# The FFN weight's tiles for the maximum are issued from ScalarE's queue instead of SyncE's

## The chip, the cores and the metric

One Trainium2 chip, all 8 cores, one launch. The metric is device time in microseconds of the slowest core. Each core has one half (1024 rows) of a batch's sequence of 2048; the K and V work is done for all 2048 rows on both cores of a pair.

## The reference

```python
xn = layernorm(x)                                  # x: (4, 2048, 2048) f32
Q = relu(xn @ Wq.T + bq) * decay;  K = relu(xn @ Wk.T + bk) * decay;  V = xn @ Wv.T + bv
KV = einsum('bhnd,bhne->bhde', K, V)               # 16 heads of 128
Z = 1 / (einsum('bhnd,bhd->bhn', Q, K.sum(n)) + 1e-6)
s = (einsum('bhnd,bhde->bhne', Q, KV) * Z) @ Wo.T + bo
f = (layernorm(xn) @ sign(weight).T) * max(abs(weight)) * gamma + beta
return x + s * silu(f)
```

## The kernel before

The program normalises and transposes x, makes Q, and then runs 32 blocks: four groups of heads with eight blocks each. A block makes K and V for two tiles of 128 rows by a seven-product scheme of 2 x 2 halves, whose sums and differences VectorE makes, and adds K^T V to an accumulator. Between the products of groups 1 to 3 TensorE does the attention numerators of the group before ("pairs"), and SyncE swaps each finished head with the next Q from DRAM.

The scalar max(abs(weight)) needs the whole FFN weight once: 32 loads of 512 KB go to two tiles, WM0 and WM1, and VectorE reduces each, two in a block (an "early" and a "late" one) in the last two blocks of group 0 and in blocks 1 to 7 of groups 1 and 2. A load into a WM tile waits until the reduction two before it is done. All these loads stand in SyncE's program between the exchanges and the loads of the denominators.

Of the kernel before, what the change touches and what calls it, by code (L numbers as in the profile page):

```python
# [18 lines left out]
TOWN = 1024  # L19
SEQ = 2048  # L20
KC = 16
TT = 16
NG = 4
NPB = 8
# [28 lines left out]
def build_program():  # L53
    nc = bass.Bass("TRN2", target_bir_lowering=False)
    ap = {}
# [20 lines left out]
    with ExitStack() as es:  # L76
        sem = {s: es.enter_context(nc.semaphore(s)) for s in SEMS}
        base = (nc.sbuf_base + 63) // 64 * 64

        def at(name, shape, dt, off):  # L80
            return nc.alloc_sbuf_tensor_at(name, list(shape), dt, offset=base + off)
# [20 lines left out]
        WM = [at(f"WM{i}", (128, TOWN), F32, WM_O + 4 * K1 * i) for i in range(2)]  # L102
# [172 lines left out]
        def maxes(g, b):  # L275

            if g == 0 and b >= 6:
                return 2 * b - 12, 2 * b - 11
            if 1 <= g < 3 and b:
                return 4 + 14 * (g - 1) + 2 * (b - 1), 5 + 14 * (g - 1) + 2 * (b - 1)  # L280
            return None, None

        def x2_chunks(g, b):

            return range(3 * b - 3, KC if b == 5 else 3 * b) if g == 3 and 1 <= b < 6 else ()
# [6 lines left out]
        def sync_prog(E):  # L292
# [6 lines left out]
            def load_bk(g):  # L299
                if g >= 2:  # L300
                    E.wait_ge(sem["c21"], NPB * (g - 1))
                E.dma_start(out=bkB[g % 2][:, :], in_=ap["bk_r"][0:1, g * 512:(g + 1) * 512].to_broadcast([128, 512])
                            ).then_inc(sem[f"bk{g % 2}_in"], 16)

            def load_bv(g):
                if g:
                    E.wait_ge(sem["kv_ev"], 5 * g)
                E.dma_start(out=bvB[:, :], in_=ap["bv_r"][0:1, g * 512:(g + 1) * 512].to_broadcast([128, 512])
                            ).then_inc(sem["bv_in"], 16)
# [14 lines left out]

            def load_max(i):

                if i >= 2:
                    E.wait_ge(sem["mx"], i - 1)
                else:
                    E.wait_ge(sem["xnd"], TT)  # L330
                E.dma_start(out=WM[i % 2][:, :],
                            in_=ap["ws"][i // 2 * 128:(i // 2 + 1) * 128, i % 2 * TOWN:(i % 2 + 1) * TOWN]
                            ).then_inc(sem[f"wm{i % 2}_in"], 16)

            def den_out(g):

                for tt in range(2):
                    E.wait_ge(sem["den_ev"], 2 * g + tt + 1)
                    E.dma_start(out=ap["dn"][4 * g:4 * g + 4, tt * 512:(tt + 1) * 512], in_=RB[tt][0:4, :]
                                ).then_inc(sem["dn_out"], 16)  # L340
                E.wait_ge(sem["dn_out"], 32 * (g + 1))
                if g:
                    E.wait_ge(sem["rc_out"], 16 * g)
                E.dma_start(out=dc[:, :], in_=ap["dn"][4 * g:4 * g + 4, :].rearrange("h (q j) -> (h q) j", j=32)
                            ).then_inc(sem["dc_in"], 16)

            def den_back(g):

                E.wait_ge(sem["dc_r"], g + 1)
                E.dma_start(out=ap["rc"][4 * g:4 * g + 4, :].rearrange("h (q j) -> (h q) j", j=32), in_=dc[:, :]  # L350
                            ).then_inc(sem["rc_out"], 16)
                E.wait_ge(sem["rc_out"], 16 * (g + 1))
                for a in range(8 * g, 8 * g + 3):
                    load_rb(a)
# [9 lines left out]
            def after_pairs(g, b):  # L364

                for a in pairs_in(g, b):
                    if a is not None and a % 8 + 3 < 8:
                        load_rb(a + 3)
                    if a is not None and a % 2 and a // 2 < 12:
                        swap_head(a // 2)  # L370

            def load_ws(w, b):
                E.dma_start(out=WS[w][:, :], in_=ap["ws"][(2 * b + w) * 128:(2 * b + w + 1) * 128, :]
                            ).then_inc(sem[f"ws{w}_in"], 16)
# [19 lines left out]
            load_max(1)  # L394
            for n in range(6, NKV):
                g, b = divmod(n, NPB)
                early, late = maxes(g, b)
                if g and b == 0:
                    if g >= 2:
                        after_pairs(g - 1, 7)  # L400
                    if g < 3:
                        load_bk(g + 1)
                    load_bv(g)
                if g and b == 1:
                    den_out(g - 1)
                if g and b == 2:
                    den_back(g - 1)
                if early is not None and early + 2 < 2 * KC:
                    load_max(early + 2)
                if g:  # L410
                    after_pairs(g, b - 1)
                if late is not None and late + 2 < 2 * KC:
                    load_max(late + 2)
                if g == 3 and b == 5:
                    E.wait_ge(sem["p4"], NPB * (NG - 1) + 4)
                    E.wait_ge(sem["x2"], KC)
                    load_ws(0, 0)
                    E.dma_start(out=WSX, in_=ap["ws"][128:256, :].rearrange("p (k c) -> p k c", c=256)
                                ).then_inc(sem["wsx_in"], 16)
# [110 lines left out]
        def act_prog(E):  # L530
# [7 lines left out]
            def normalise(i):  # L538
                E.wait_ge(sem["nm"], i + 1)
                if i >= 2:  # L540
                    E.wait_ge(sem["tr1"], i - 1)
                E.activation(out=xn[i % 2][:, :], in_=xf[i % NXF][:, :], func=AF.Identity,  # L542
                             scale=rstd[:, i:i + 1], bias=nmr[:, i:i + 1]).then_inc(sem["xnd"], 1)
# [14 lines left out]
            def k_relu(out, src, tile, name):  # L558
                E.activation(out=out[:, :], in_=src[:, :], func=AF.Relu,  # L559
                             scale=decf[:, tile:tile + 1]).then_inc(sem[name], 1)  # L560

            def relu_j(n):
                E.wait_ge(sem["c21"], n + 1)
                if n:
                    E.wait_ge(sem["kvj"], n)
                k_relu(KSj, Kt, 2 * (n % NPB) + 1, "krj")

            def x2_out(kc):
                E.wait_ge(sem["x2a"], kc + 1)
                E.activation(out=x2T[:, kc * TOWN:(kc + 1) * TOWN], in_=x2tmp[:, :], func=AF.Identity,  # L570
                             bias=cst[:, C_LNB + kc:C_LNB + kc + 1]).then_inc(sem["x2"], 1)

            def den_copy(g):

                for tt in range(2):
                    E.wait_ge(sem["den_mm"], 2 * g + tt + 1)
                    if g:
                        E.wait_ge(sem["at_o"], 8 * g)
                    E.copy(out=RB[tt][0:4, :], in_=pt[tt][0:4, :]).then_inc(sem["den_ev"], 1)
# [84 lines left out]
            for n in range(NKV):  # L664
                g, b = divmod(n, NPB)
                late = n < 4
                if g and b == 1:
                    den_copy(g - 1)
                if n:
                    relu_j(n - 1)  # L670
                if late:
                    normalise(8 + 2 * n)
                if n == NKV - 1:
                    sign2(0)
                kcs = x2_chunks(g, b)
                if kcs:
                    x2_out(kcs[0])
                E.wait_ge(sem["p5"], n + 1)
                if n:
                    E.wait_ge(sem["c22"], n)  # L680
                E.copy(out=E5[:, :], in_=BZ).then_inc(sem["ke5"], 1)
                if n == NKV - 1:
                    sign1(0)
                if late:
                    normalise(9 + 2 * n)
                if kcs:
                    x2_out(kcs[1])
                E.wait_ge(sem["p6"], n + 1)
                if n:
                    E.wait_ge(sem["c12"], n)  # L690
                E.copy(out=E2[:, :], in_=pm[n % 2][:, :]).then_inc(sem["ke2"], 1)  # L691
                E.wait_ge(sem["c11"], n + 1)
                if n:
                    E.wait_ge(sem["kvi"], n)
                k_relu(KSi, E1, 2 * b, "kri")
                for kc in kcs[2:]:
                    x2_out(kc)
                if late:
                    trans_out(8 + 2 * n)
                    if n < 3:  # L700
                        deviation(10 + 2 * n)
                        deviation(11 + 2 * n)
                    trans_out(9 + 2 * n)
# [36 lines left out]
            for n in range(NB):  # L740
                b = NB + n
# [855 lines left out]
```

## Time and profile before

| | |
|---|---|
| Time, median of 3 runs | 800.52 us (799.14 to 800.72) |
| Profiled execution, slowest of 8 cores | 798.8 us span (785.2 to 798.8 us) |
| TensorE busy | 746.9 us (94%) |
| VectorE busy | 498.2 us (62%) |
| ScalarE busy | 262.5 us (33%) |
| Chain that ended last | PE 75%, DMA 9%, DVE 8%, issue 5%, ACT 1% |
| WM loads | 32, 512 KB each, 5.7 us median to landing |
| Reductions of WM | 32, 1211 ns mean, 9.1 us of idle time before them |

Times in the profile are microseconds unless marked ns. PE is TensorE, DVE VectorE, ACT ScalarE, POOL GpSimd, SPq the queue that SyncE issues to. The chain is followed back from the last instruction to what released each step.

### The profile page before, as it was taken

How to read it: one execution, taken by the hardware profiler on the slowest of the kernel's cores; microseconds unless marked ns; L12 is line 12 of the kernel's file. 1: busy time of each engine (PE TensorE's matmuls, PEld its weight loads, DVE VectorE, ACT ScalarE, POOL GpSimd, SP SyncE). 2: the span in 40 equal slices, each digit the busy share in tenths (PEclk: the TensorE clock that was granted, in tenths of full speed). 3: DMA queues.
4: the chain of work that ended last, by engine and by line, in shares of the span. 5: the costliest groups of instructions: out<-in, count | busy, mean ns of one | idle time of the engine just before them, and what ended most of it. 6: DMA issues, size and time to landing. Idle time of an engine off the chain costs nothing.

```text
span 798.8 us, 12161 instructions; the slowest of 8 cores (785.2 to 798.8 us)
## 1 busy us (share of the span) xinstructions
PE 746.9 (94%) x3721; PEld 352.2 (44%) x3795; DVE 498.2 (62%) x742; ACT 262.5 (33%) x336; POOL 43.3 (5%) x90
## 2 busy tenths in 40 slices
PE   0699999999999999999999899999999999899896
PEld 0354444455544444444444344444444444344342
DVE  4540002898468757688667687787953434787776
ACT  3562212455411211112112112444356666311111
POOL 0021100000200000000100000000001002210000
PEclk9999999999999999999999999999999999999999
DMA  8999994550683288833696710121468975999952
GB/s 236 246 172 166 185 187 145 156 180 9 123 153 95 49 164 206 183 131 117 127 216 145 191 62 16 47 61 39 158 208 205 315 227 139 212 195 225 265 187 106
DMA packets 40525, 124.86 MB, mean 156 GB/s; under 512 B 5616, under 2 KB 6768, under 8 KB 36496
## 3 DMA queue, kind: packets, MB, share of 16 engines
q1 hardware_dynamic: 28944, 90.53, 35.9%
q0 software_dynamic: 11520, 33.56, 27.9%
q8 instruction: 34, 0.56, 0.3%
q14 instruction: 27, 0.22, 0.1%
HBM read 142.81 MB, written 14.81 MB: 197 GB/s over the span
## 4 chain that ended last, share of the span: by engine, by line
PE 75%; DMA 9%; DVE 8%; issue 5%; ACT 1%; SPq 1%; DVEq 0%; ACTq 0%
PE pm L1299 56%; PE pm L1248 14%; DMA yT<-outF 2%; DMA od<-QR 2%; PE kvp L1278 2%; PE pt L1235 2%; DVE m_E L829 2%; DVE XT L832 1%; DMA xf<-x 1%; DMA m_RB<-rc 1%; DMA WS<-ws 1%; DMA rc<-m_dc 1%; PE pt L1271 1%; PE pt L1260 1%; DVE m_bst L770 1%
## 5 line engine op out<-in xcount | busy, mean ns | idle before, releaser
L1299 PE MATMUL pm<-WR,SX 128*128 128x512 bf16 x498 | 120.4, 380 | 0.7
L1299 PE MATMUL pm<-WR,XT 128*128 128x512 bf16 x502 | 120.0, 379 | 0.6
L1299 PE MATMUL pm<-WT,SX 128*128 128x512 bf16 x501 | 119.5, 379 | 0.8
L1248 PE MATMUL pm<-XT,WQ 128*128 128x512 bf16 x500 | 112.7, 385 | 3.4 <-DVE XT L784 2.9
L829 DVE TENSOR_TENSOR m_E<-pm,m_E 128x512 f32<-128x512 f32 x80 | 55.1, 688 | 62.1 <-PE pm L1299 62.1
L559 ACT ACTIVATE m_KSj<-m_Kt,m_decf 128x512 bf16<-128x512 f32 x32 | 23.1, 722 | 195.9 <-DVE m_Kt L829 195.9
L1248 PEld LDWEIGHTS pm<-XT,WQ 128*128 128x128 bf16 x512 | 50.4, 99 | 63.9 <-issue 6.0
L1299 PEld LDWEIGHTS pm<-WR,SX 128*128 128x128 bf16 x512 | 50.1, 98 | 60.1 <-issue 1.1
L1299 PEld LDWEIGHTS pm<-WR,XT 128*128 128x128 bf16 x512 | 49.6, 98 | 59.7 <-issue 1.3
L1299 PEld LDWEIGHTS pm<-WT,SX 128*128 128x128 bf16 x512 | 48.4, 98 | 54.3 <-issue 2.4
L770 DVE BATCH_NORM_STATS2 m_bst<-xf 128x6 f32<-128x512 f32 x64 | 39.5, 680 | 47.9 <-DMA xf<-x 47.9
L1299 PE MATMUL pm<-WT,XT 128*128 128x512 bf16 x248 | 60.7, 384 | 3.0 <-DVE m_Vxj L829 2.6
L1299 PE MATMUL pm<-XT 128*128 128x512 bf16 x204 | 49.3, 384 | 6.0 <-DVE m_E L829 5.7
L1299 PE MATMUL pm<-x2T,XT 128*128 128x512 bf16 x189 | 43.7, 379 | 0.7 <-ACT m_E L727 0.6
L825 DVE TENSOR_REDUCE m_maxg<-WM 128x1 f32<-128x1024 f32 x32 | 38.7, 1211 | 9.1 <-DMA WM<-ws 9.0
L1299 PE MATMUL pm<-XT,SG 128*128 128x512 bf16 x188 | 43.2, 379 | 0.7 <-DVE m_E L829 0.5
L691 ACT COPY m_E<-pm 128x512 f32<-128x512 f32 x32 | 18.6, 581 | 71.0 <-PE pm L1299 71.0
L1235 PE MATMUL pt<-m_idb,xn 128*128 128x128 bf16 x224 | 19.0, 241 | 24.1 <-ACT xn L542 14.4
L829 DVE TENSOR_TENSOR m_Vxi<-pm,m_E 128x512 bf16<-128x512 f32 x32 | 22.1, 691 | 26.1 <-PE pm L1299 25.9
L555 ACT ACTIVATE QST<-pm,m_cst 128x512 bf16<-128x512 f32 x24 | 16.5, 686 | 62.1 <-PE pm L1248 62.1
L1299 PEld LDWEIGHTS pm<-WT,XT 128*128 128x128 bf16 x256 | 23.8, 98 | 26.3 <-issue 4.0
L542 ACT ACTIVATE xn<-xf,m_nmr,m_rstd 128x2048 bf16<-128x2048 f32 x16 | 33.5, 2091 | 5.8 <-DVE m_nmr L779 5.8
(137 smaller groups left out, 861.1 us busy)
## 6 DMA issues: line engine op xcount, KB each, us to landing
xf<-x SPq DMA_DIRECT2D x16, 1024.0 KB, 8.8
WM<-ws SPq DMA_DIRECT2D x32, 512.0 KB, 5.7
WS<-ws SPq DMA_DIRECT2D x15, 1024.0 KB, 6.6
WQ<-wq POOLq DMA_DIRECT2D x16, 512.0 KB, 19.3
WR<-wk POOLq DMA_DIRECT2D x16, 512.0 KB, 11.5
WR<-wv POOLq DMA_DIRECT2D x16, 512.0 KB, 14.2
m_RB<-rc SPq DMA_DIRECT2D x32, 256.0 KB, 7.5
xres<-xT SPq DMA_DIRECT2D x16, 512.0 KB, 11.8
```

The source lines that it names most:

```text
L542: E.activation(out=xn[i % 2][:, :], in_=xf[i % NXF][:, :], func=AF.Identity, scale=rstd[:, i:i + 1], bias=nmr[:, i:i + 1]).then_inc(sem["x ...
L555: E.activation(out=q_store(dq)[:, tt * 512:(tt + 1) * 512], in_=pm[u % 4][:, :], func=AF.Relu, bias=cst[:, C_BQ + dq:C_BQ + dq + 1]).then_ ...
L559: E.activation(out=out[:, :], in_=src[:, :], func=AF.Relu, scale=decf[:, tile:tile + 1]).then_inc(sem[name], 1)
L691: E.copy(out=E2[:, :], in_=pm[n % 2][:, :]).then_inc(sem["ke2"], 1)
L770: E.bn_stats(out=bst[i % 2][:, 6 * j:6 * j + 6], in_=xf[i % NXF][:, 512 * j:512 * (j + 1)]).then_inc(sem["bn"], 1)
L825: E.reduce_max(out=maxg[:, i:i + 1], in_=WM[i % 2][:, :], axis=AX.X, apply_absolute_value=True).then_inc(sem["mx"], 1)
L829: return E.tensor_tensor(out=out, in0=in0, in1=in1, op=ALU.add).then_inc(sem[name], 1)
L832: return E.tensor_tensor(out=out, in0=in0, in1=in1, op=ALU.subtract).then_inc(sem[name], 1)
L1235: E.transpose(out=ptb[half][:, k * 128:(k + 1) * 128], in_=xn[i % 2][:, (8 * half + k) * 128:(8 * half + k + 1) * 128], identity=idb[:, :])
L1248: m = E.matmul(out=pm[u % 4][:, :], lhsT=WQ[dq][:, kc * 128:(kc + 1) * 128], rhs=XT[:, kc * SEQ + tt * 512:kc * SEQ + (tt + 1) * 512], sta ...
L1278: m = E.matmul(out=kvp[:, i * 256:i * 256 + 129], lhsT=KS[:, i * 128:(i + 1) * 128], rhs=Vx[:, i * 129:(i + 1) * 129], start=(first and i ...
L1299: m = E.matmul(out=bank, lhsT=lhs(k), rhs=rhs(k), start=(first and k == 0), stop=(last and k == 7), skip_group_check=True)
```

## The change

WM0's and WM1's first loads stay on SyncE. The other thirty are issued by ScalarE: the early one after the copy of BZ into E5, and the late one after the activation that makes KSj, in the block after its reduction. SyncE's program no longer waits on the reductions.

```diff
@@ sync_prog
             def load_max(i):
-                if i >= 2:
-                    E.wait_ge(sem["mx"], i - 1)
-                else:
-                    E.wait_ge(sem["xnd"], TT)
+                E.wait_ge(sem["xnd"], TT)
                 E.dma_start(out=WM[i % 2][:, :],
                             in_=ap["ws"][i // 2 * 128:(i // 2 + 1) * 128, i % 2 * TOWN:(i % 2 + 1) * TOWN]
                             ).then_inc(sem[f"wm{i % 2}_in"], 16)
@@
             for n in range(6, NKV):
                 g, b = divmod(n, NPB)
-                early, late = maxes(g, b)
...
-                if early is not None and early + 2 < 2 * KC:
-                    load_max(early + 2)
                 if g:
                     after_pairs(g, b - 1)
-                if late is not None and late + 2 < 2 * KC:
-                    load_max(late + 2)
@@ act_prog
+            def load_max(i):
+
+                E.wait_ge(sem["mx"], i - 1)
+                E.dma_start(out=WM[i % 2][:, :],
+                            in_=ap["ws"][i // 2 * 128:(i // 2 + 1) * 128, i % 2 * TOWN:(i % 2 + 1) * TOWN]
+                            ).then_inc(sem[f"wm{i % 2}_in"], 16)
@@
                 if n:
                     relu_j(n - 1)
+                    before = maxes((n - 1) // NPB, (n - 1) % NPB)[1]
+                    if before is not None and before + 2 < 2 * KC:
+                        load_max(before + 2)
@@
                 if kcs:
                     x2_out(kcs[1])
+                early_max = maxes(g, b)[0]
+                if early_max is not None and early_max + 2 < 2 * KC:
+                    load_max(early_max + 2)
                 E.wait_ge(sem["p6"], n + 1)
```

## Rows read from the trace of the kernel before

**Rows 1.** The timeline, 428 to 478 us: start, us, engine, line, what, [idle before].

```profile
433.71 0.72 ACT L559 ACTIVATE m_KSj<-m_Kt,m_decf 128x512 bf16<-128x512 f32 x1 [7.20 <-DVE m_Kt L829]
...
446.30 0.72 ACT L559 ACTIVATE m_KSj<-m_Kt,m_decf 128x512 bf16<-128x512 f32 x1 [6.80 <-DVE m_Kt L829]
...
454.92 1.22 DVE L825 TENSOR_REDUCE m_maxg<-WM 128x1 f32<-128x1024 f32 x1 [5.10 <-DMA WM<-ws]
456.06 2.28 DVE L832 TENSOR_TENSOR WR<-WR,WR 128x4096 bf16<-128x4096 bf16 x1
...
459.09 0.40 PE L1278 MATMUL kvp<-m_Vxi,m_KSi 128*128 128x129 bf16 x4 [2.78 <-DVE m_Vxi L829]
460.29 2.93 PE L1299 MATMUL pm<-WT,XT 128*128 128x512 bf16 x8 [0.80 <-DVE m_Vxj L829]
```

**Rows 2.** Windows: us, busy us of each engine, PEclk, DMA share, GB/s.

```profile
440.00:475.00 35.00, 31.26 (x150) 14.31 (x152) 24.93 (x32) 5.03 (x8) 0.00 (x0) 0.95 0.54 139
```

**Rows 3.** Landing of WM's loads, 283 to 345 us.

```profile
DMA to landing us min/median/max: 4.5/6.7/13.2
```

## The prediction

> While the maxima are taken, TensorE sets the time: at 440 to 475 us it is busy for 31.26 of 35 us. A block of seven products takes about 12.6 us (KSj starts at 433.71 and at 446.30 us) [rows 1, 2].
>
> What the change removes: near 450 us a weight load stands behind a head's exchange in SyncE's program. VectorE stood 5.10 us before its maximum, and TensorE 2.78 and 0.80 us; the next product took 2.93 us, at a granted clock of 0.95 over the stretch [rows 1, 2]. With smaller waits of this kind I put the removable time at 5 to 7 us. Issuing falls to ScalarE, which is idle for 6.80 us and more before KSj [rows 1].
>
> What it adds: a late half's load no longer goes out when its maximum is done, about 8 us before the end of the block, but behind the next block's KSj (446.30 + 0.72 us). The late maximum wants the data at 449.8 us (454.92 - 5.10), under 3 us later. Landing took 4.5 to 13.2 us, with a median of 6.7 us, where other transfers ran [rows 1, 3]. So VectorE waits, and a loop arises: KSj, load, maximum 1.2, the two V adds, four more VectorE operations, Kt, and KSj again: 6.6 us plus the landing, against TensorE's 12.6 us. VectorE has some 1.5 us of slack, so landings over about 6.4 us for the first stop TensorE, and the block that also has WR's subtraction (2.28 us) [rows 1] stops with 4 us. Twelve blocks are of this kind; with 7 us for those under weight loads I get about 5 us a group beyond the slack, 10 us for two. Sum: 10 - 6 = +4 us.
>
> The strongest way to the other side: on a queue of its own a load lands in 4 to 5.5 us even beside the other transfers, the loop never binds, and only the removed waits count: about 795 us.
>
> I predict 804.5 us, between 794 and 820 us; faster 0.30, within 0.2% 0.11, slower 0.59.

## The result, and the profile after

The changed kernel takes 826.75 us (median of 4 runs, 822.79 to 828.25) against 799.83 us before (799.05 to 800.72): a ratio of 1.0311, 95% interval 1.0286 to 1.0336. It is slower, by more than the range of the prediction allowed. The profiled execution's slowest core spans 825.2 us and its fastest 809.4 us, against 798.8 and 785.2 us before, so every core became slower. Some executions of the kernel before and of one below ran with whole groups of cores at a lower granted clock and took 901 to 941 us; the medians and ratios of this document leave them out.

The groups of lines of the profile after that carry it (line, engine, operation, busy us, mean ns | idle time before, and what ended it), and its loads for the maximum:

```profile
L830 DVE TENSOR_REDUCE m_maxg<-WM 128x1 f32<-128x1024 f32 x32 | 38.8, 1214 | 55.2 <-DMA WM<-ws 55.2
...
WM<-ws ACTq DMA_DIRECT2D x30, 512.0 KB, 6.4
```

VectorE stands 55.2 us before the 32 reductions, where it stood 9.1 us before. The timeline after, of VectorE, has four long waits. Its last line is the reduction that answers to the stalled one in [rows 1], the thirtieth of the 32; its wait fell from 5.10 to 1.79 us:

```profile
290.57 0.69 DVE L834 TENSOR_TENSOR m_E<-pm,m_E 128x512 f32<-128x512 f32 x1 [1.03 <-PE pm L1304]
301.76 1.22 DVE L830 TENSOR_REDUCE m_maxg<-WM 128x1 f32<-128x1024 f32 x1 [10.51 <-DMA WM<-ws]
...
348.75 1.22 DVE L830 TENSOR_REDUCE m_maxg<-WM 128x1 f32<-128x1024 f32 x1 [9.54 <-DMA WM<-ws]
...
423.08 1.22 DVE L830 TENSOR_REDUCE m_maxg<-WM 128x1 f32<-128x1024 f32 x1 [10.82 <-DMA WM<-ws]
...
467.05 1.22 DVE L830 TENSOR_REDUCE m_maxg<-WM 128x1 f32<-128x1024 f32 x1 [7.45 <-DMA WM<-ws]
...
479.50 1.22 DVE L830 TENSOR_REDUCE m_maxg<-WM 128x1 f32<-128x1024 f32 x1 [1.79 <-DMA WM<-ws]
```

The four with long waits are late reductions. The same four wait 5.8 to 10.8 us on every one of the eight cores, and no other reduction waits more than 3.8 us on any. The timeline of ScalarE has the issues of the loads that they waited for (289.01 us is the early tile's load, right behind the late one):

```profile
288.03 0.33 ACTq L568 DMA_DIRECT2D WM<-ws  x1
289.01 0.33 ACTq L568 DMA_DIRECT2D WM<-ws  x1
...
335.93 0.34 ACTq L568 DMA_DIRECT2D WM<-ws  x1
...
409.03 0.33 ACTq L568 DMA_DIRECT2D WM<-ws  x1
...
456.33 0.33 ACTq L568 DMA_DIRECT2D WM<-ws  x1
```

From the issue to the start of the reduction it is 13.7, 12.8, 14.1 and 10.7 us (301.76 - 288.03 and so on). The first was wanted at 291.25 us (301.76 - 10.51), 3.2 us after its issue; the other three were wanted 3.2 to 3.3 us after theirs. GpSimd issues its weight loads in pairs of 512 KB, and the four late loads are those that go out 2.4 to 2.6 us behind such a pair (its pairs start at 285.64, 333.37, 406.64 and 453.77 us). What the waits do to TensorE, from the timeline of TensorE after:

```profile
303.73 0.59 PE L1283 MATMUL kvp<-m_Vxi,m_KSi 128*128 128x129 bf16 x4 [5.98 <-DVE m_Vxi L834]
304.93 3.57 PE L1304 MATMUL pm<-WT,XT 128*128 128x512 bf16 x8 [0.60 <-DVE m_Vxj L834]
...
350.71 0.59 PE L1283 MATMUL kvp<-m_Vxi,m_KSi 128*128 128x129 bf16 x4 [5.24 <-DVE m_Vxi L834]
351.31 2.98 PE L1304 MATMUL pm<-WT,XT 128*128 128x512 bf16 x8
...
425.05 0.59 PE L1283 MATMUL kvp<-m_Vxi,m_KSi 128*128 128x129 bf16 x4 [6.30 <-DVE m_Vxi L834]
426.24 3.07 PE L1304 MATMUL pm<-WT,XT 128*128 128x512 bf16 x8 [0.60 <-DVE m_Vxj L834]
...
469.02 0.40 PE L1283 MATMUL kvp<-m_Vxi,m_KSi 128*128 128x129 bf16 x4 [3.14 <-DVE m_Vxi L834]
469.62 3.56 PE L1304 MATMUL pm<-WT,XT 128*128 128x512 bf16 x8 [0.20 <-DVE m_Vxj L834]
```

TensorE stops about 23 us in the stretch from 280 to 500 us, 22 us of it at these four loads. Before, it stopped 5.4 us in all while the maxima were taken:

```profile
PE kvp L1278 <- DVE m_Vxi L829: 3.0, 2, 2.8
PE pm L1299 <- DVE m_Vxj L829: 2.4, 3, 0.8
```

After each of the four stops TensorE runs slow for a while: eight matmuls took 2.98 to 3.57 us, where undisturbed eights take 1.89 us. The windows after (us, busy time of PE, PEld, DVE, ACT, POOL, granted clock, DMA share, GB/s) show the clock. The first line covers the clock times of [rows 2]. It looks alike by chance: its stall is at 469 us, in another block and behind a late load, while the block that stalled before now comes later and costs TensorE 0.43 us:

```profile
440.00:475.00 35.00, 31.66 (x154) 14.43 (x153) 21.48 (x31) 5.75 (x9) 1.07 (x2) 0.95 0.61 136
302.00:309.00 7.00, 4.66 (x14) 1.86 (x15) 5.60 (x9) 0.00 (x0) 0.00 (x0) 0.53 1.02 222
230.00:500.00 270.00, 247.00 (x1213) 113.59 (x1211) 178.64 (x244) 47.38 (x76) 8.52 (x16) 0.96 0.59 129
```

The landing at 283 to 345 us, which answers to [rows 3]:

```profile
DMA to landing us min/median/max: 4.2/10.4/16.9
```

The decisive comparison is in the trace of the kernel before, at the same place. Its timeline has the loads with the long landing (the first two of the three in this line, 283 to 300 us) and the reductions that used them, and the landing of those two:

```profile
289.86 14.93 SPq L331 DMA_DIRECT2D WM<-ws  x3
...
303.18 1.22 DVE L825 TENSOR_REDUCE m_maxg<-WM 128x1 f32<-128x1024 f32 x1 [0.63 <-DMA WM<-ws]
306.48 1.22 DVE L825 TENSOR_REDUCE m_maxg<-WM 128x1 f32<-128x1024 f32 x1 [0.28 <-DMA WM<-ws]
...
DMA to landing us min/median/max: 13.2/13.2/13.2
```

Both loads issued at 289.9 and 293.1 us landed after 13.2 us there too, but the reductions waited 0.63 and 0.28 us, as each load had been sent some 13 us ahead of its use. The long landing is not new. The lead over it was lost.

### The profile page after: what moved, and what is told of

Its sections match the earlier page's. It is cut to its first block, busy times and chain, and to the rows that moved or that the text cites. A ratio compares the mean times of both kernels' runs of the same rounds, so it can differ in the third digit from the quotient of the medians.

```text
span 825.2 us, 12235 instructions; the slowest of 8 cores (809.4 to 825.2 us)
## 1 busy us (share of the span) xinstructions
PE 758.1 (92%) x3795; PEld 353.7 (43%) x3795; DVE 497.0 (60%) x742; ACT 262.3 (32%) x336; POOL 43.4 (5%) x90
## 4 chain that ended last, share of the span: by engine, by line
PE 75%; DMA 10%; DVE 8%; issue 5%; ACT 1%; DVEq 1%; SPq 0%; ACTq 0%
PE pm L1304 56%; PE pm L1253 14%; DMA WM<-ws 6%; DMA yT<-outF 2%; DVE m_E L834 2%; PE pt L1240 2%; PE kvp L1283 2%; DVE XT L837 1%; DMA xf<-x 1%; PE pt L1276 1%; PE pt L1265 1%; DVE m_Vxj L834 1%; DVE m_bst L775 1%; DVE m_Vxi L834 1%; DVE outF L1018 1%
## 5 line engine op out<-in xcount | busy, mean ns | idle before, releaser
L830 DVE TENSOR_REDUCE m_maxg<-WM 128x1 f32<-128x1024 f32 x32 | 38.8, 1214 | 55.2 <-DMA WM<-ws 55.2
L1304 PE MATMUL pm<-WT,XT 128*128 128x512 bf16 x256 | 66.1, 405 | 2.2 <-DVE m_Vxj L834 2.2
L1304 PE MATMUL pm<-x2T,XT 128*128 128x512 bf16 x192 | 45.7, 390 | 2.4 <-ACT m_E L732 2.4
L1240 PE MATMUL pt<-m_idb,xn 128*128 128x128 bf16 x224 | 19.0, 241 | 24.1 <-ACT xn L534 14.3
L1304 PEld LDWEIGHTS pm<-WT,XT 128*128 128x128 bf16 x256 | 24.7, 102 | 29.9 <-issue 10.1
L1304 PEld LDWEIGHTS pm<-XT 128*128 128x128 bf16 x208 | 20.1, 99 | 32.2 <-issue 10.2
```

The costliest lines, as they stand in the source:

```text
L830: E.reduce_max(out=maxg[:, i:i + 1], in_=WM[i % 2][:, :], axis=AX.X, apply_absolute_value=True).then_inc(sem["mx"], 1)
L1240: E.transpose(out=ptb[half][:, k * 128:(k + 1) * 128], in_=xn[i % 2][:, (8 * half + k) * 128:(8 * half + k + 1) * 128], identity=idb[:, :])
L1304: m = E.matmul(out=bank, lhsT=lhs(k), rhs=rhs(k), start=(first and k == 0), stop=(last and k == 7), skip_group_check=True)
```

## Experiments

Theory A says that the place of the late load in ScalarE's program costs the time: it leaves some 8 us too late, and a long landing is then waited for. Theory B says that it is ScalarE's queue and ScalarE's program: a third stream beside the others, and copies held up behind waits for reductions.

**The late load at once, still from ScalarE.**

```diff
                 if n:
                     relu_j(n - 1)
-                    before = maxes((n - 1) // NPB, (n - 1) % NPB)[1]
-                    if before is not None and before + 2 < 2 * KC:
-                        load_max(before + 2)
...
                 k_relu(KSi, E1, 2 * b, "kri")
+                late_max = maxes(g, b)[1]
+                if late_max is not None and late_max + 2 < 2 * KC:
+                    load_max(late_max + 2)
```

> The changed kernel, with one move: ScalarE issues the late tile's load at the end of the block in which its reduction ran, right behind the activation that makes KSi, instead of behind the next block's KSj. Queue, engine, size and number of the loads are those of the changed kernel. Theory A (the place of the late load: it goes out about 9 us too late, so that a landing of 13.7 us is waited for in full): VectorE's waits for WM fall from 55.2 us to under 6 us, TensorE's big stops go, the granted clock goes back to about 0.995, and the time is 792 to 799 us, the gain of 2 to 7 us over the kernel before being what the exchanges on SyncE no longer hold up. Theory B (ScalarE's queue: a third stream beside SyncE's and GpSimd's makes every transfer land later, and ScalarE's own waits on the reductions hold its copies back): the place matters little, time stays above 815 us.

Measured: 794.62 us (791.88 to 796.78, 10 runs) against 799.13 us for the kernel before on the same chip (11 runs), ratio 0.9939, interval 0.9911 to 0.9966: a gain clear of the scatter, but under 1%. Its windows, TensorE's wait on VectorE from 225 to 500 us, and its loads for the maximum at 283 to 345 us:

```profile
230.00:500.00 270.00, 268.85 (x1370) 126.94 (x1369) 204.14 (x281) 57.63 (x90) 8.53 (x16) 1.00 0.56 131
```

```profile
PE pt L1276 <- DVE m_s11r L1164: 1.1, 1, 1.1
```

```profile
DMA to landing us min/median/max: 4.2/9.3/13.9
```

Theory A holds, and B falls as the cause of the loss. The loads from ScalarE's queue land no sooner (up to 13.9 us, with a median of 9.3 us in this stretch where it was 6.7 us before; whether the queue makes the median longer is open, but it costs no time). ScalarE even waits 34.1 us for reductions, ahead of its copies into E2. On the slowest core TensorE has no stop left in this stretch that a reduction causes (its one wait is 1.1 us, for the scalar's last step); two other cores have one of 1.5 and one of 1.9 us. VectorE's waits for WM are 6.6 us in all, a little over the 6 us expected.

**The late load late, from SyncE.** The kernel before, with this edit:

```diff
+                prev = maxes((n - 1) // NPB, (n - 1) % NPB)[1]
+                if prev is not None and prev + 2 < 2 * KC:
+                    E.wait_ge(sem["krj"], n)
+                    load_max(prev + 2)
                 if early is not None and early + 2 < 2 * KC:
                     load_max(early + 2)
                 if g:
                     after_pairs(g, b - 1)
-                if late is not None and late + 2 < 2 * KC:
-                    load_max(late + 2)
```

> The kernel before, all loads on SyncE's queue, with one change: the late tile's load is issued in the next block and only after that block's KSj activation is done, as the changed kernel does it on ScalarE. Theory A (place): about as slow as the changed kernel or slower still, 820 to 840 us, since a head's exchange can hold SyncE besides; VectorE waits over 45 us for WM. Theory B (ScalarE's queue): nothing is issued on ScalarE, so the time is 798 to 806 us.

Measured: 818.73 us (816.06 to 822.79, 3 runs), ratio 1.0244, interval 1.0184 to 1.0305. The timeline of its VectorE and of its TensorE:

```profile
301.61 1.22 DVE L827 TENSOR_REDUCE m_maxg<-WM 128x1 f32<-128x1024 f32 x1 [8.78 <-DMA WM<-ws]
...
347.06 1.22 DVE L827 TENSOR_REDUCE m_maxg<-WM 128x1 f32<-128x1024 f32 x1 [8.80 <-DMA WM<-ws]
```

```profile
303.57 0.59 PE L1280 MATMUL kvp<-m_Vxi,m_KSi 128*128 128x129 bf16 x4 [4.25 <-DVE m_Vxi L831]
...
349.03 0.59 PE L1280 MATMUL kvp<-m_Vxi,m_KSi 128*128 128x129 bf16 x4 [4.49 <-DVE m_Vxi L831]
```

With the old queue and the new place alone, the stalls stand at the same blocks, VectorE waits 58.5 us for WM, and 20 of the 27 us of loss are there. This is theory A from the other side, with a time just under its 820 us. What makes the rest was not shown: the intervals of the two ratios overlap, and this kernel also lacks the gain from freeing SyncE's program.

**A quarter of the late load.**

```diff
+                w = TOWN // 4 if i % 2 else TOWN
-                E.dma_start(out=WM[i % 2][:, :],
-                            in_=ap["ws"][i // 2 * 128:(i // 2 + 1) * 128, i % 2 * TOWN:(i % 2 + 1) * TOWN]
+                E.dma_start(out=WM[i % 2][:, 0:w],
+                            in_=ap["ws"][i // 2 * 128:(i // 2 + 1) * 128, i % 2 * TOWN:i % 2 * TOWN + w]
```

> The changed kernel, but ScalarE's late loads fetch only the first quarter of the tile's columns (128 KB instead of 512 KB); the reduction still reads the whole tile, so the maximum leaves out three quarters of the late halves. Times and places of the issues are unchanged. Theory A (the landing of the late load is what VectorE waits for): the landing shrinks to 2 to 6 us, the waits for WM to under 15 us, time 797 to 806 us. Theory B (ScalarE's program is delayed by the issues and the waits on the reductions): ScalarE issues as much as before, so time stays above 815 us.

Measured: 812.47 us, one run, with waits for WM of 33.7 us: 14 us better than the changed kernel and short of what theory A forecast. The DMA view at 283 to 345 us and the timelines of this kernel say why:

```profile
WM<-ws ACTq DMA_DIRECT2D x4, 512.0 KB, 9.2
...
WM<-ws ACTq DMA_DIRECT2D x4, 128.0 KB, 7.2
```

```profile
287.56 0.33 ACTq L569 DMA_DIRECT2D WM<-ws  x1
...
298.04 1.22 DVE L831 TENSOR_REDUCE m_maxg<-WM 128x1 f32<-128x1024 f32 x1 [7.25 <-DMA WM<-ws]
...
300.01 0.40 PE L1284 MATMUL kvp<-m_Vxi,m_KSi 128*128 128x129 bf16 x4 [2.73 <-DVE m_Vxi L835]
```

A fourth of the bytes still took a median of 7.2 us to land. The four late loads that had taken 13.6, 12.7, 14.0 and 10.6 us to land now took 10.4, 10.1, 10.4 and 11.1 us. So the load's own size is part of the landing, and worth 14 of the 32 us that the late place costs; the larger part of each long landing is not its bytes.

**Light weights beside it.** The changed kernel, with GpSimd's pieces of Wk and Wv for groups 2 and 3 cut to an eighth:

```diff
+                    m = 256 if g > 1 else 2048
-                    E.dma_start(out=WR[g % 2][j][:, c * 2048:(c + 1) * 2048],
-                                in_=w[g * 128:(g + 1) * 128, c0 + c * 2048:c0 + (c + 1) * 2048]
+                    E.dma_start(out=WR[g % 2][j][:, c * 2048:c * 2048 + m],
+                                in_=w[g * 128:(g + 1) * 128, c0 + c * 2048:c0 + c * 2048 + m]
```

> The changed kernel, but for groups 2 and 3 GpSimd loads only an eighth of each piece of Wk and Wv (256 of 2048 columns), so those groups compute with mostly old weights; everything else, the loads for the maximum with their places among it, is as in the changed kernel. If the long landings (13.7 us at 288 us) come from the weight transfers beside them, landings fall to 4 to 6 us, VectorE's waits for WM to under 12 us, and the time to 794 to 804 us. If they come from the two loads for the maximum going out 1 us apart and from the three broadcasts of the denominators on SyncE, the first late load of each group still waits 5 us or more and the time stays above 808 us.

Measured: 795.14 us, one run, with landings of 4.5 to 8.6 us (median 6.8) at 283 to 345 us. The time is that of the forecast for the weight transfers. The landings and the waits for WM are not: the landings stayed above 4 to 6 us, and the waits are 29.9 us in 13 pieces where under 12 us were expected. None is over 4.5 us, as in its timeline:

```profile
296.12 1.22 DVE L831 TENSOR_REDUCE m_maxg<-WM 128x1 f32<-128x1024 f32 x1 [4.48 <-DMA WM<-ws]
...
335.90 1.22 DVE L831 TENSOR_REDUCE m_maxg<-WM 128x1 f32<-128x1024 f32 x1 [4.44 <-DMA WM<-ws]
```

TensorE stops for at most 0.8 us at any of them (1.5 us on the worst of the other cores). So the long landings come from the weight transfers of the next group running beside the load, and the late place costs time only where it meets them. That the two loads for the maximum go out 1 us apart is not needed for a long landing: with the late load at once they went out at 288.34 and 292.04 us, 3.7 us apart, and took 13.0 and 13.9 us.

## Why the prediction was wrong, point by point

The main cause, outright: the change moved the issue of the late tile's load from right after its reduction to behind the KSj activation, 6 to 8 us later and only 3.2 us before the tile is wanted. Where such a load goes out just behind a pair of weight loads of the next group it takes 10.6 to 14.0 us to land, so VectorE stood 7.5 to 10.8 us at four reductions and TensorE stopped 3.3 to 6.9 us behind each. With the late load put back to the end of its own block, and still issued from ScalarE's queue, the kernel took 794.62 us; with every load on SyncE and only the late place taken over, it took 818.73 us; the kernel before took 799 us and the changed one 826.75 us.

- *TensorE sets the time while the maxima are taken.* Right before the change and with the late load put back, where it is busy for 268.85 of 270 us from 230 to 500 us. In the changed kernel it is busy for 247.00 of them, and the late loads set the time at four blocks.
- *The change removes 5 to 7 us of waiting behind the heads' exchanges.* Right in kind. With the late load put back this part stands alone: 799.13 - 794.62 = 4.5 us, and by the interval of the ratio (0.9911 to 0.9966) between 2.7 and 7.1 us.
- *Issuing from ScalarE costs nothing.* Right for the path: with the late load put back ScalarE issues all thirty loads and waits 34.1 us for reductions ahead of its copies into E2, and the kernel is faster than before.
- *The late load leaves under 3 us before its use, and VectorE waits.* Right in mechanism: measured 3.2 us, and 55.2 us of waits in the place of 9.1 us.
- *Landings over about 6.4 us stop TensorE.* Right within about 1 us. At the four long landings (13.6, 12.7, 14.0, 10.6 us) TensorE stopped 6.6, 5.2, 6.9 and 3.3 us, which puts the limit at 7.0 to 7.5 us. The late loads that took up to 6.7 us led to stops of 0.5 us or less. In a block with a weight subtraction on VectorE (2.28 us) the limit was put at 4 us; two loads of 5.5 and 5.2 us there led to stops of 0.5 and 0.4 us, so it lies nearer 5 us. With the weight transfers cut to an eighth, the first of the four landed after 7.6 us, TensorE stopped 0.8 us, and the kernel took 795.14 us.
- *Loads under the weight transfers land in 7 us, which makes 10 us over two groups.* This is the step that failed. I took the median of a stretch for the loads that matter. Its maximum, 13.2 us, stood in the same line, and the trace before has two loads with exactly that landing while a group's weights were loading, hidden only by their lead of 13 us. The four late loads that go out 2.4 to 2.6 us behind a pair of weight loads took 13.6, 12.7, 14.0 and 10.6 us. Over the limit of 6.4 us these make 25 us, where the sum had 10.
- *The loop of KSj, load and reduction binds block after block.* Right as a formula and wrong in where it binds. The loop was put at 6.6 us plus the landing, which gives 20.2, 19.3, 20.6 and 17.2 us at the four loads; from KSj to KSj those blocks took 21.6, 19.5, 21.4 and 17.9 us. But it was spread over twelve blocks, and the loss came in these four. At the others VectorE waited at most 3.3 us and TensorE's stops were 0.5 us or less.
- *No price for the clock.* The sum had none, though the stall of the kernel before already showed 0.95 beside it. After a stop of 5.98 us the granted clock was 0.53 from 302 to 309 us, near the lower of its two levels, 1.2 of 2.4 GHz, and eight matmuls took 3.57 us instead of 1.89 us. Behind the four stops the slowed matmuls took 6.7 us more than at full clock; before, the one slowed group took 1.0 us more. So the clock made 5.7 us that no term had. The Trainium skill, "TensorE: Matmul & The Clock Gate", section "HAM oscillation — how this bites in real kernels", describes a matmul stream that falls to the low clock each time it waits for a DMA. The trace agrees, with 0.53 behind a wait for VectorE, which itself waited for a load.

The books, on the slowest cores of the two profiles: from the K^T V product at 233 us to the first product of the denominators behind the last maximum, 255.5 us became 279.0 us, 23.6 us more. Stops of 24.1 us against 6.4 us make +17.7 us (both with 1 us for the scalar's last step), the slowed matmuls +5.7 us, together 23.4 us. The other 2.8 us between the two spans (825.2 - 798.8 = 26.4 us) lie outside the maxima, most of them at a wait for a ScalarE copy near 655 us that the kernel with the late load put back has too. The cost of the late place is 826.75 - 794.62 = 32 us, three times the 10 us of the sum; less the gain of 4.5 us it gives the measured 27 us.

Two rivals were tested. Were ScalarE's queue the cause, the kernel with all thirty loads on it would not take 794.62 us; nor did a queue of its own make the loads land in 4 to 5.5 us, as the other side of the forecast supposed, for they took up to 13.9 us. Were it the bytes of the late load alone, a quarter of them would have brought the time back. It took 812.47 us in its one run, which is 14 us of the 32, and the four late loads still took 10.1 to 11.1 us. The Trainium skill, "DMA: Bandwidth & Descriptors", section "Issuing engines are not separate DMA queues", says that transfers from whichever engine run on the same 16 DMA engines and interleave; the trace agrees, since beside the weight transfers a load took up to 13.2 us from SyncE's queue and up to 13.9 us from ScalarE's.

Open: how much of a long landing is the number of streams at one engine and how much is the memory that the cores share was not measured. Open too is why the late place cost 32 us where ScalarE issues the loads (826.75 against 794.62 us) and 20 us where SyncE does (818.73 against 799.13 us).

## What to carry to other kernels

When a load moves to another engine's program, work out its lead anew: the time from its new place to its use, against the longest landing seen in that stretch and not against the median. A load that follows a reduction belongs right behind the thing that frees its buffer, even if the engine waits there, provided that engine has idle time. Where TensorE would stop, price the slower clock after the stop as well, from a row where it has already happened.

## What the runs showed of the hardware that was not expected

Four loads of 128 KB that went out just behind a pair of weight loads landed after 10.1 to 11.1 us, where 512 KB at the same places took 10.6 to 14.0 us: a quarter of the bytes for little less time. And 29.9 us of VectorE's waits, in pieces of up to 4.5 us, cost no time to speak of (795.14 us in one run, with the weight transfers cut to an eighth), while 55.2 us with four pieces of 7.5 to 10.8 us cost 32 us. The sum of such waits says little; their largest pieces against the slack say it.
